# The last attention of a decoder runs batch by batch between its heads, and its weights are quantised one stage earlier

**Profile.** The page is one execution under the profiler, slowest core; times in us unless marked ns, Lnnn a source line. Parts: engine busy times, 40 slices in busy tenths (PEclk is TensorE's granted clock), DMA queues, the critical chain, the costliest instruction groups (busy, mean ns, idle before and its releaser), DMA issues. The chain is left out here.

```text
span 1633.9 us, 32123 instructions
## 1 busy us (share of the span) xinstructions
PE 1481.6 (91%) x11146; PEld 1062.2 (65%) x11146; DVE 1159.2 (71%) x2840; ACT 872.7 (53%) x1956; POOL 344.7 (21%) x315
## 2 busy tenths in 40 slices
PE   6799999999999999999999999869779999888884
PEld 4566767757767767667677677655665677755553
DVE  3778778878878878788788787543336766575676
ACT  2675565654664755755657556152214666435552
POOL 2213213213113122132132132027202100040001
PEclk9899999999999999999999999789989999997896
DMA  3112112012022021121120220106000000000000
GB/s 134 54 26 71 45 26 71 17 53 64 9 68 55 16 71 51 19 71 45 26 71 17 54 71 3 24 23 254 1 1 1 1 2 1 1 26 1 1 2 26
DMA packets 125082, 64.17 MB, mean 39 GB/s; under 512 B 107457, under 2 KB 112577, under 8 KB 122337
## 3 DMA queue, kind: packets, MB, share of 16 engines
q1 hardware_dynamic: 90064, 60.81, 12.5%
q10 hardware_dynamic: 34960, 2.63, 1.5%
HBM read 55.93 MB, written 7.47 MB: 39 GB/s over the span
## 5 line engine op out<-in xcount | busy, mean ns | idle before, releaser
L964 DVE SCALAR_TENSOR_TENSOR d_act_t<-d_raw,d_taps,d_act_t 128x1024 f32<-128x1024 f32 x192 | 249.0, 1305 | 50.7 <-ACT d_act_t L482 46.2
L641 PE MATMUL d_ps<-x_feat,d_w 128*128 128x512 f32 x512 | 253.9, 631 | 1.0 <-DVE d_s L938 1.0
L454 POOL TENSOR_TENSOR d_sqsum<-d_sqsum,d_sqo 128x512 f32<-128x512 f32 x64 | 81.7, 1277 | 418.1 <-ACT d_sqo L607 413.6
L641 PEld LDWEIGHTS d_ps<-x_feat,d_w 128*128 128x128 f32 x512 | 94.1, 196 | 93.5 <-issue 89.0
L423 POOL TENSOR_TENSOR d_e<-d_gb,d_future 128x512 f32<-128x512 f32 x64 | 93.4, 1489 | 181.4 <-DVE d_inv L1020 143.2
L686 PE MATMUL d_ps<-d_wo,d_dl 128*128 128x256 f32 x544 | 122.1, 382 | 8.1 <-ACT d_vtok L549 6.5
L686 PEld LDWEIGHTS d_ps<-d_wo,d_dl 128*128 128x128 f32 x544 | 102.0, 190 | 34.2 <-ACT d_vtok L549 18.9
L554 ACT ACTIVATE d_sz<-d_ps 128x512 f32<-128x512 f32 x64 | 38.4, 656 | 149.0 <-PE d_ps L641 148.9
L641 PE MATMUL d_ps<-x_feat,d_wz 128*128 128x512 f32 x256 | 118.0, 593 | 0.0
L479 ACT COPY d_raw<-d_ps 128x512 f32<-128x512 f32 x128 | 74.9, 585 | 57.2 <-PE d_ps L641 55.1
L549 ACT ACTIVATE d_vtok<-d_ps,d_srk 128x128 f32<-128x128 f32 x256 | 67.9, 416 | 63.7 <-issue 62.4
(11 more groups left out here) (331 smaller groups left out, 3385.2 us busy)
## 6 DMA issues: line engine op xcount, KB each, us to landing
d_gb<-d_rows SPq DMA_DIRECT2D x16, 1024.0 KB, 5.6
d_w<-in_w SPq DMA_DIRECT2D x16, 512.0 KB, 3.5
d_wo<-in_wout SPq DMA_DIRECT2D x17, 256.0 KB, 2.8
d_wz<-in_wz SPq DMA_DIRECT2D x16, 256.0 KB, 2.8
d_blocks_u<-d_inv SPq DMA_DIRECT2D x16, 256.0 KB, 2.0
d_nblk<-d_blocks_n SPq DMA_DIRECT2D x16, 128.0 KB, 2.0
d_u<-d_blocks_u SPq DMA_DIRECT2D x128, 16.0 KB, 2.0
m_wqn<-in_m_wqn SPq DMA_DIRECT2D x1, 2048.0 KB, 10.0
```

What stands on the lines that cost most here:

```text
L454: pool.tensor_tensor(sqsum[:, :, c, :], sqsum[:, :, c, :], sqo[:, g, :, :], ALU.add).then_inc(sq_added, 1)
L641: last = pe.matmul(out, weights[:, k, f * P:(f + 1) * P], x.feat[:, k, half * 512:(half + 1) * 512], start=k == 0, stop=k == KT - 1)
L964: dve.scalar_tensor_tensor(acc, raw[:, f, :, k:k + S], taps[:, f * TAPS + k:f * TAPS + k + 1], acc, ALU.mult, ALU.add).then_inc(conv_step, 1)
```

**Old kernel.**

| What | Value |
|---|---|
| Median of three runs | 1639.31 us |
| Profiled execution, its own time | 1635.71 us |
| Its span | 1633.9 us |
| TensorE matmul (PE) busy | 1481.6 us, 91% |
| TensorE weight load (PEld) busy | 1062.2 us, 65% |
| VectorE (DVE) busy | 1159.2 us, 71% |
| ScalarE (ACT) busy | 872.7 us, 53% |
| GpSimd (POOL) busy | 344.7 us, 21% |
| DMA, mean over the span | 39 GB/s |

**Task.**

```python
def _dyn_quant(x):
    s = jnp.maximum(jnp.max(jnp.abs(x), axis=-1, keepdims=True) / 127.0, EPS)
    q = jnp.clip(jnp.round(x / s), -127.0, 127.0)
    return (q, s)
...
def _w8a8_linear(x, w, b):
    qx, sx = _dyn_quant(x)
    qw, sw = _quant_weight(w)
    y = jnp.einsum('bnc,oc->bno', qx, qw) * (sx * sw[:, 0])
    return y + b
...
q = _w8a8_linear(x, wq, bq).reshape(B, N, H, D).transpose(0, 2, 1, 3)
k = (cond @ wk.T + bk).reshape(B, L, H, D).transpose(0, 2, 1, 3)
v = (cond @ wv.T + bv).reshape(B, L, H, D).transpose(0, 2, 1, 3)
scores = jnp.einsum('bhnd,bhld->bhnl', q, k) * inv_sqrt_d + mask[:, None]
attn = jax.nn.softmax(scores, axis=-1)
o = jnp.einsum('bhnl,bhld->bhnd', attn, v)
o = o.transpose(0, 2, 1, 3).reshape(B, N, C)
return _w8a8_linear(o, wo, bo)
...
x = _layernorm(x + _L1_attn_ref(x, L1_attn_Wq, L1_attn_Wkv_a, L1_attn_kv_norm_w, L1_attn_Wkv_b, L1_attn_Wo), axis=-1)
x = _layernorm(x + _L1_xattn_ref(x, ctx_2048, mask_BxSxS2_ff0, L1_xattn_wq, ...), axis=-1)
x = _layernorm(x + _L1_ffn_ref(x, L1_ffn_factors, L1_ffn_bias), axis=-1)
```

**Patch.** Keys, values, quantised queries and outputs of a batch are worked on between the heads of another batch, at fixed steps; only those of the first batch stand ahead of the heads and those of the last behind them. The weights of the two integer maps are quantised on VectorE one small operation per head during the second batch of the latent attention, and turned at its end. The layer norm that ends the latent attention is no longer turned into feature order, which the next stage doesn't read, and its last batch is normalised at the start of the quantised attention. Memory for the weights in work is held in the latent attention; for room, the token experts' buffer of float token numbers is now the first of their masks. In the core of the diff, `next_due` and `due` give the batch whose turn it is at a step.

```diff
+            quant.scale_rows(pool)
...
-                if b and n == 15 and g < HEADS:
-                    ln.copy(act, b - 1, ps[:, YBANK, :])
-            ln.root(act, B - 1)
-            ln.copy(act, B - 1, ps[:, YBANK, :])
+            quant.copy_turned(act, ps)
 
...
-            pe.wait_ge(y_done, B)
-            ln.turn(pe, B - 1, ps[:, YBANK, :])
+            quant.turn(pe, ps, x.const)
...
                     add_output(b - 1)
+                    dve.wait_ge(y_done, b)
+                    ln.statistics(dve, b - 1)
                 if b and n == 14 and g < HEADS:
                     ln.normalize(dve, b - 1)
                 if g >= 7 and g % 4 == 3:
                     copy_attended((g - 7) // 4)
+                if b == 1:
+                    quant.quantize_step(weight_chain, x.const, n)
             add_output(B - 1)
-            ln.normalize(dve, B - 1)
 
 
...
+    def quantize_step(self, c, const, n):
+
+        dve, w2, w2i = c.eng, self.w2, self.w2i
+        if n < 13:
+            if n:
+                dve.wait_ge(c.sem, c.n)
+            else:
+                dve.wait_ge(self.w_in, 32)
+        if n == 0:
+            c.step(dve.tensor_reduce(self.amax[:, :], w2[:, :, :], AX, ALU.max, apply_absolute_value=True))
+        elif n == 1:
+            c.step(dve.tensor_scalar(self.scale[:, :], self.amax[:, :], 1.0 / QMAX, SMIN, ALU.mult, ALU.max))
+        elif n == 2:
+            c.step(dve.reciprocal(self.inv[:, :], self.scale[:, :]))
+        elif n < 7:
+            t = n - 3
+            c.step(dve.tensor_scalar(w2i[:, t, :], w2[:, t, :], self.inv[:, t:t + 1], QMAX, ALU.mult, ALU.min))
+        elif n == 7:
+            c.step(dve.tensor_scalar(w2i[:, :, :], w2i[:, :, :], -QMAX, MAGIC, ALU.max, ALU.add))
+        elif n == 8:
+            c.step(dve.tensor_scalar(w2i[:, :, :], w2i[:, :, :], MAGIC, None, ALU.subtract))
+        elif n < 13:
+            t = n - 9
+            c.step(dve.tensor_scalar(self.diag[:, t, :], const[:, C_ID, :], self.scale[:, t:t + 1], None, ALU.mult))
+
+    def turn(self, pe, ps, const):
+
+        pe.wait_ge(self.chain, self.STEPS)
+        for n in range(2):
+            for o in range(KT):
+                for k in range(KT):
+                    last = pe.transpose(ps[:, n, k * D + o * P:k * D + (o + 1) * P],
+                                        self.w2i[:, n * KT + o, k * P:(k + 1) * P], const[:, C_ID, :])
+            last.then_inc(self.wt_mm, 1)
+        for o in range(2 * KT):
+            last = pe.matmul(ps[:, 2, o * P:(o + 1) * P], const[:, C_ONES, :], self.diag[:, o, :], start=True, stop=True)
+        last.then_inc(self.row_mm, 1)
+
+    def copy_turned(self, act, ps):
+        for n in range(2):
+            act.wait_ge(self.wt_mm, n + 1)
+            act.copy(self.wt[:, n, :, :], ps[:, n, :].rearrange("p (k n) -> p k n", k=KT)).then_inc(self.wt_done, 1)
+        act.wait_ge(self.row_mm, 1)
+        act.copy(self.wrow[:, :, :].rearrange("p a n -> p (a n)"), ps[:, 2, :]).then_inc(self.row_done, 1)
...
+        X_TURN, X_MAP, Q_TURN, X_LEAD = 2, 3, 5, PB
+        O_TURN, O_QUANT, I_TURN, Y_MAP, Y_ROOT, Y_NORM, N_TURN = 12, 13, 15, 16, 17, 18, 19
+        LAST = (B - 1) * PB + N_TURN + 1
...
+        def kv_pair(step):
+
+            b, m = divmod(step // 2, PB // 2)
+            return (b + 1, m) if m < 3 and b + 1 < B else None
+
+        def kv_bank(b, m):
+            return ([6, 7, 3] if b == 0 else [7, 6, 7])[m]
...
+            clear(two(0))
+            ones(1, two(0))
+            pool.wait_ge(qp_zero, 1)
+            bias_queries(0)
+            clear(slice(CH, NT))
+            ones(3, slice(CH, NT))
+            for b in range(B - 1):
+                bias_tokens(b)
+            pool.wait_ge(ln_in.normed, CH)
+            bias_tokens(B - 1)
             pool.wait_ge(qp_zero, 2)
-            for t in range(NT):
-                pool.wait_ge(qn_done, t + 1)
-                pool.tensor_tensor(qp[:, t, :, 0:XD], qn[:, t, :].rearrange("p (h n) -> p h n", h=XH),
...
+            copy_keys(0, 0)
+            copy_keys(0, 1)
+            copy_integers("x", 0)
+            ln_in.root(act, B - 1)
...
+            pe.wait_ge(c_in, 48)
+            for g in range(HG):
+                key_product(0, g)
+            turn_integers("x", 0, x_quant)
+            for c in range(CH):
+                value_product(0, c)
+            integer_map("m", 0, 0, "x")
             turn_queries(0)
             turn_queries(1)
             for step in range(LAST):
                 if step < NP:
                     scores(step)
+                if next_due(step, X_TURN) is not None:
+                    turn_integers("x", next_due(step, X_TURN), x_quant)
+                if next_due(step, X_MAP) is not None:
+                    integer_map("m", next_due(step, X_MAP), 0, "x")
                 for t in q_tiles(step):
                     turn_queries(t)
                 if turned_pair(step) is not None:
                     turn_p(2 * turned_pair(step))
+                if kv_pair(step) is not None and step < NP:
+                    next_context(step)
+                if turned_pair(step) is not None:
                     turn_p(2 * turned_pair(step) + 1)
                 if step >= 4 and step % 2 == 0 and (step - 4) // 2 < NP // 2:
                     attend((step - 4) // 2)
                 for t in o_tiles(step):
                     turn_output(t)
-            pe.wait_ge(o_quant, 1)
-            turn(xi, ot_mm)
-            integer_map(1, ot_done, y_mm)
-            for j in range(NT // 2):
-                ln.turn(pe, j, ps[:, j, :])
+                if due(step, I_TURN) is not None:
+                    turn_integers("i", due(step, I_TURN), o_quant)
+                if due(step, Y_MAP) is not None:
+                    integer_map("y", due(step, Y_MAP), 1, "i")
+                if due(step, N_TURN) is not None:
+                    b = due(step, N_TURN)
+                    ln.turn(pe, b, claim("n", b))
 
         @block.vector
         def _(dve):
             c = Chain(dve, chain)
-            quantize(c, dve, x.tok[:, :, :], xi[:, :, :], xamax[:, :], xscale[:, :], xinv[:, :], NT)
...
+            def quantize_batch(src, b, done):
+                n = quantize(c, src[:, two(b), :], xi[:, two(b), :], xamax[:, two(b)], xscale[:, two(b)],
+                             xinv[:, two(b)], CH)
+                dve.wait_ge(chain, n)
+                dve.sem_inc(done, 1)
+
+            def add_value_bias(b):
+                dve.wait_ge(kv_mm, b * 3 + 3)
+                dve.tensor_tensor(vs[:, two(b), :, 0:XD],
+                                  ps[:, kv_bank(b, 2), :].rearrange("p (t h n) -> p t h n", t=2, n=XD),
+                                  bc(rows[:, 1, :].rearrange("p (h n) -> p h n", n=XD), 2), ALU.add).then_inc(v_done, 1)
+
+            def scale_map(kind, b, row):
+                dve.wait_ge(t_mm, turned_at(kind, b))
+                for t in (2 * b, 2 * b + 1):
+                    last = dve.scalar_tensor_tensor(qn[:, t, :], bank(kind, b)[:, (t % 2) * D:(t % 2 + 1) * D],
+                                                    xscale[:, t:t + 1], wrow[:, row, :], ALU.mult, ALU.mult)
+                last.then_inc(t_dve, 1)
...
+            quantize_batch(x.tok, 0, x_quant)
+            ln_in.statistics(dve, B - 1)
             dve.wait_ge(vs_set, 2)
-            for j in range(NT // 2):
-                dve.wait_ge(kv_mm, 2 * HG + j + 1)
-                dve.tensor_tensor(vs[:, 2 * j:2 * j + 2, :, 0:XD],
-                                  ps[:, j, :].rearrange("p (t h n) -> p t h n", t=2, n=XD),
-                                  bc(rows[:, 1, :].rearrange("p (h n) -> p h n", n=XD), 2), ALU.add).then_inc(v_done, 1)
-            dve.wait_ge(row_scaled, 1)
-            for t in range(NT):
...
+                if step % 2 and kv_pair(step) is not None and kv_pair(step)[1] == 2:
+                    if step < PB:
+                        dve.wait_ge(vs_set, 4)
+                    add_value_bias(kv_pair(step)[0])
+                if next_due(step, 0) is not None:
+                    quantize_batch(x.tok, next_due(step, 0), x_quant)
+                if due(step, O_QUANT) is not None:
+                    b = due(step, O_QUANT)
+                    dve.wait_ge(*emptied("o", 2 * b + 1))
+                    quantize_batch(o_all, b, o_quant)
+                if due(step, Y_MAP) is not None:
+                    b = due(step, Y_MAP)
+                    scale_map("y", b, 1)
+                    dve.wait_ge(*emptied("y", b))
+                    dve.wait_ge(with_bias, b + 1)
+                    dve.tensor_tensor(x.res[:, two(b), :], x.res[:, two(b), :], qn[:, two(b), :], ALU.add
+                                      ).then_inc(res_done, 1)
+                    dve.wait_ge(res_done, b + 1)
+                    ln.statistics(dve, b)
+                if due(step, Y_NORM) is not None:
...
```

(156 more changed lines are left out.)

217 lines of the change are left out of this document (103 added, 114 removed).

**Effect.** Run time went up by 1.4%.

The kernel became slower: 1662.04 us (median of four runs, 1651.61 to 1668.68) against 1639.45 us of the kernel before, a ratio of 1.0135 with a 95% interval of 1.0075 to 1.0194.

A forecast was written before the change was run, and what follows sets the result against it. VectorE was to nearly fill the 123 us of the last attention's heads, its long chains holding up masking. Terms: 21 + 16 + 1 - 14 - 2 = 22 us less, 1617 us, range 1603 to 1629 us.

The forecast's parts named there:

- Ahead of the heads: Last attention, first matmul of keys to first scores: 31 us before, about 10 us with one batch there, 21 us less.
- Behind the heads: Last attention, last output turned to factor sum: 29 us before, about 13 us with one batch left, 16 us less.
- End of the latent attention: Layer norm of the last batch leaves this end and the turned weights come in its place: 1 us less.
- the weights quantised in it: Latent attention: weight quantisation, some 5 us in small pieces, costs 2 us.
- Between the heads: Loop of the last attention: about 28 us of vector work and 16 us of matmuls move in; it grows 14 us.
- The slower case: Half-clock matmuls and stalling quantisations lengthen the last attention's loop by 45 us; kernel 1648 us; any slower outcome 0.05.
- The strongest rival: Follow-up theory, no chance given: matmuls moved between the heads fill TensorE; without keys and values there, stretch 35 us shorter.

**Why the prediction was wrong.**

It forecast 1617 us, 22 us faster; the kernel took 1662.04 us against 1639.45, 22.6 us slower. The parts:

- **Ahead of the heads, 21 us less:** right. From the first matmul of keys to the first scores the trace shows 10.9 us for 30.9.
- **Behind the heads, 16 us less:** right. From the last outputs turned to the factor sum it shows 14.2 us for 29.3.
- **End of the latent attention, 1 us less, and the weights quantised in it, 2 us more:** near enough. From the start of its last run of projections to the start of the next stage it is 10.9 us for 12.4, and its heads take 0.7 us longer (first to last exponential 173.2 us for 172.5).
- **Between the heads, 14 us more:** this is the step that failed. From the first scores to the last outputs turned it took 182.2 us for 122.7, 59.4 us more. The prediction moved 28 us of vector work into the heads and let them grow by 14, without a reason why half of the work would cost nothing and without a price for a held-up masking, although it named that mechanism: long dependent chains that hold up the masking. The 28 us were sized rightly (104.41 us busy for 76.41 between the first maskings of the first and the last step). But VectorE did not nearly fill that time, as was said: it was busy in only 63% of it, and its idle time grew instead of taking up work. One reading behind this term was loose: of the 20 us window from 1580 us, taken as work behind the heads, the first 8.3 us still belong to the heads.
- **The slower case,** in which added matmuls fall into half-clock stretches and each quantisation stalls the heads, was given 45 us more between the heads, 1648 us and little chance. Both halves came, at a larger size: the next batch's keys, for one, were made at a granted clock of 0.50 (four matmuls in 2.08 us from 1455.76 us), and the stalls are told below.

The main cause: VectorE's queue runs in the order written, and every piece of work that was put whole between two maskings (seven dependent operations to quantise a batch, or scaling, adding and statistics of its outputs) holds up the next masking although its scores are there, and with it the exponentials, the copies and TensorE. In one step of the changed kernel the scores were there at 1525.4 us, the masking started at 1528.9 us, and TensorE idled for 5.22 us. With the same work but one operation of such a chain per step, on other steps, the kernel took 1629.43 us, 0.38% faster than before the change (ratio 0.9962, 0.9938 to 0.9985). With the chains whole on those other steps it took 1648.04 us (ratio 1.0072, 1.0052 to 1.0092). So the length of the unbroken pieces alone is worth 18.6 us, clear of noise. What the choice of steps adds is not: 1.0072 against the changed kernel's 1.0135, with intervals that overlap.

From the first scores to the last outputs turned, VectorE was busy for nearly the same time in the changed kernel, with the chains moved but whole, and with the chains apart (112.2, 110.5 and 110.2 us; before the change 80.6). What differs is its idle time: 71.2, 53.6 and 37.3 us, and 43.1 before. So on VectorE the heads of the changed kernel grew by about 32 us of work and 28 us of idle time. Even with the chains apart they took 147.5 us, 23.9 us more than before and not 14: of 29.6 us of added work only 5.7 us went into VectorE's idle time. No run shows half of the moved work hidden, as the 14 us would have it, and so the best order that was tried gained about 5 us and not 22.

The strongest rival, that the moved matmuls fill TensorE, is out: with keys and values of all batches made ahead of the heads again, the time between the first maskings of the first and the last step was 162.8 us for 166.3, TensorE was idle for 36.3 us of it, and the kernel took 1672.02 us. The granted clock was 0.71 there for 0.79, so what these matmuls cost at an equal clock is not shown.

The Trainium skill, page "Perfetto Trace Analysis", section "Optimizing Scalar/DVE Operations", says: "If Scalar/Vector aren't saturated, but are causing bubbles on other engines, breaking up instructions may allow work to be completed sooner." The traces agree with the case it describes (63% busy, 5.22 us of idle TensorE); what was broken up here is not an instruction but a chain of them, and it gave 1629.43 us for 1648.04 on the same steps.

Still open is what the granted clock adds. In the step above it fell in the wait: it was 1.00 from 1520 to 1530 us and 0.50, which is 1.2 GHz, from 1531 to 1541 us, and a step's scores took 2.08 us for 1.13. Between the first maskings of the first and the last step its mean was 0.84 before, 0.79 after the change and 0.95 with the chains apart. On TensorE most of the difference between the last two is matmuls that took less time (137.7 us busy for 108.7), and only 9.9 us is idle time. The mean does not follow the idle share alone: TensorE was idle for 12% of that time before and for 15% with the chains apart. With useless matmuls put into the waits of the changed kernel the mean rose to 0.85, yet the time was 163.6 us for 166.3, and the kernel took 1654.97 us, a ratio of 1.0118 whose interval overlaps with the changed kernel's. So the order of VectorE's work is shown to cost the time; how much of it comes by direct waits and how much by the clock that falls in them is not.

**What to carry to other kernels.**

Work that is moved into a running loop must be sized by its longest unbroken piece on each in-order queue, against the slack that the loop has there in one step, and not by its sum against the idle time of the engine. Where it is a chain of operations, give each step one of them. Keeping two such pieces out of one step may help as well; no run here shows that by itself. An engine that is busy in 63% of a stretch can still set its length, and idle time in a loop is not room: with the best order tried, 29.6 us of added work found 5.7 us of it.

**What the runs showed of the hardware.**

Some of VectorE's operations on data in SBUF grew longer while GpSimd worked. In the first batch of the changed kernel, with GpSimd adding biases from 1457.30 to 1462.35 us, the timeline shows for the quantisation of queries

```profile
1457.40 0.68 DVE L1854 TENSOR_REDUCE q_xamax<-x_tok 128x2 f32<-128x512 f32 x1
...
1458.83 2.39 DVE L1858 TENSOR_SCALAR q_xi<-x_tok,q_xinv 128x256 f32<-128x256 f32 x2
...
1461.26 1.37 DVE L1860 TENSOR_SCALAR q_xi<-q_xi 128x512 f32<-128x512 f32 x1
1462.66 0.43 DVE L1861 TENSOR_SCALAR q_xi<-q_xi 128x512 f32<-128x512 f32 x1
```

and in the second batch, with GpSimd idle,

```profile
1500.36 0.68 DVE L1854 TENSOR_REDUCE q_xamax<-x_tok 128x2 f32<-128x512 f32 x1
...
1501.48 0.61 DVE L1858 TENSOR_SCALAR q_xi<-x_tok,q_xinv 128x256 f32<-128x256 f32 x2
1502.13 0.43 DVE L1860 TENSOR_SCALAR q_xi<-q_xi 128x512 f32<-128x512 f32 x1
```

The reduction took 0.68 us in both, so it did not grow; the last operation of the first batch, after GpSimd had ended, took 0.43 us. This cost about 2.7 us once and is not the cause of the loss. The Trainium skill, page "SBUF — State Buffer", section "SBUF: two separate sides", says that GpSimd shares a pair of ports with VectorE's operations of a two-port mode, and that one of the two holds it alone for a whole instruction; the durations here fit that, but no view shows the mode of these operations and no run here tried it by itself.
